# A bf16 bias in three rows, rings of three in the edge stage, and x - 1 on ScalarE, in a graph attention kernel

**Trace summary.** How to read it: one execution, slowest core, us unless ns; L and a number is a source line. 1 busy time by engine, 2 the same in 40 slices (tenths; PEclk the granted TensorE clock), 3 DMA queues, 4 the chain that set the end, 5 groups by cost and what they waited for, 6 DMA issues and landing times. The chain is left out here.

```text
span 5417.6 us, 76249 instructions
## 1 busy us (share of the span) xinstructions
PE 3362.9 (62%) x17766; PEld 2489.8 (46%) x17767; DVE 3637.0 (67%) x8271; ACT 2352.5 (43%) x8913; POOL 3359.0 (62%) x3149
## 2 busy tenths in 40 slices
PE   6774377777777777777777777534565555546430
PEld 2332255555555555555555555424454444545330
DVE  9787588888888888888888888588122222222228
ACT  2331166666666666666666666616121212112100
POOL 3332466666666666666666666257677777777760
PEclk8776688988888888888988888765777777878755
DMA  4332565555555565666555555356211121212155
GB/s 141 109 109 76 111 154 154 155 155 150 153 152 156 154 156 153 154 153 154 154 151 150 154 155 154 77 140 177 64 40 38 37 41 37 41 33 43 35 154 166
DMA packets 568230, 641.33 MB, mean 118 GB/s; under 512 B 170899, under 2 KB 492358, under 8 KB 568007
## 3 DMA queue, kind: packets, MB, share of 16 engines
q1 hardware_dynamic: 406295, 350.18, 23.1%
q0 software_dynamic: 124224, 251.64, 20.9%
q10 hardware_dynamic: 37488, 37.50, 2.1%
HBM read 485.78 MB, written 153.20 MB: 118 GB/s over the span
## 5 line engine op out<-in xcount | busy, mean ns | idle before, releaser
L1143 POOL DMA_INDIRECT gnn_row<-xlx,gnn_rec x1764 | 1888.6, 1071 | 1025.3 <-issue 676.2
L1293 ACT ACTIVATE gnn_row<-gnn_row 128x64 f32<-128x64 f32 x7056 | 1726.8, 343 | 0.0
L1957 POOL DMA_INDIRECT gate_tg<-tab,gate_idx x1075 | 1053.6, 980 | 329.0 <-issue 327.4
L1200 PE MATMUL gnn_pa<-gnn_row,gnn_hot 128*128 128x281 f32 x3528 | 1032.2, 440 | 25.6 <-ACT gnn_row L1293 18.9
L1999 PE MATMUL gate_pU<-xr_ab,gate_w 128*128 x1600 | 419.3, 422 | 622.6 <-ACT gate_hid L2049 601.2
L1200 PEld LDWEIGHTS gnn_pa<-gnn_row,gnn_hot 128*128 128x128 f32 x3528 | 705.0, 211 | 208.7 <-ACT gnn_row L1293 32.0
L1186 PE MATMUL gnn_pz<-xr_ab,gnn_hot_t 128*128 x3528 | 756.1, 300 | 0.0
L1999 PEld LDWEIGHTS gate_pU<-xr_ab,gate_w 128*128 128x128 f32 x1600 | 341.5, 215 | 688.1 <-ACT gate_hid L2049 610.9
L861 DVE TENSOR_TENSOR gnn_z<-gnn_pz,gnn_row 128x512 f32<-128x512 f32 x882 | 598.1, 678 | 0.1
L866 DVE SCALAR_TENSOR_TENSOR gnn_z<-gnn_z,gnn_att 128x512 f32<-128x512 f32 x882 | 596.7, 677 | 0.0
L871 DVE TENSOR_REDUCE gnn_lg<-gnn_z 128x8 f32<-128x512 f32 x882 | 592.8, 672 | 0.0
(11 more groups left out here) (382 smaller groups left out, 4483.4 us busy)
## 6 DMA issues: line engine op xcount, KB each, us to landing
acc<-gnn_cur SPq DMA_DIRECT2D x441, 140.5 KB, 4.3
gnn_low<-g_low SPq DMA_DIRECT2D x441, 128.0 KB, 4.4
gnn_stk<-stack SPq DMA_DIRECT2D x441, 96.0 KB
gnn_row<-xlx,gnn_rec POOLq DMA_INDIRECT x1764
z<-gate_z ACTq DMA_DIRECT2D x100, 256.0 KB, 2.2
mix_z<-z SPq DMA_DIRECT2D x100, 256.0 KB, 6.9
stack<-front_cut SPq DMA_DIRECT2D x25, 768.0 KB, 4.6
gate_tg<-tab,gate_idx POOLq DMA_INDIRECT x1075
```

Of the source, the lines that this page charges most:

```text
L1143: pool.indirect_dma_start(out=row[:, S * par + G * j + t, 0:WL], out_offset=None, in_=xlx_d, in_offset=bass.IndirectOffsetOnAxis(ap=rec[:, ...
L1200: last = nc.tensor.matmul(pa[g][:, 0:RW], hot[:, g, t, :], row[:, S * par + G * j + t, :], start=(t == 0), stop=(t == G - 1))
L1293: last = nc.scalar.activation(row[:, at, cols], row[:, at, cols], ACT.Copy, scale=row[:, at, D + h:D + h + 1])
L1957: pool.indirect_dma_start(out=tg[:, u, w * TW:(w + 1) * TW], out_offset=None, in_=tab_d, in_offset=bass.IndirectOffsetOnAxis(ap=idx[:, u, ...
```

**Timings so far.**

| what | value |
|---|---|
| median of 3 runs | 5440.33 us (5419.65 to 5441.33) |
| the profiled execution: its time, its span | 5419.47 us, 5417.6 us |
| granted TensorE clock, mean | 0.797 of full |
| busy share: TensorE, VectorE, ScalarE, GpSimd | 62%, 67%, 43%, 62% |
| HBM traffic | 118 GB/s over the span |

**Reference program.**

```python
# the layer of the front, edge and node stages; x is normalized first
x_l = (x @ W_l + b_l).reshape(N, H, C)
x_r = (x @ W_r + b_r).reshape(N, H, C)
e = x_l[src] + x_r[dst] + (ea @ W_e).reshape(-1, H, C)
e = where(e > 0, e, 0.2 * e)
logits = einsum('ehc,hc->eh', e, att)
a = exp(logits - segment_max(logits, dst)[dst])
alpha = a / segment_sum(a, dst)[dst]
out = segment_sum(x_l[src] * alpha[..., None], dst)
out = out.reshape(N, H * C) + x @ W_res + bias
x = x + elu(out)            # elu: the x - 1 of the node stage enters here
# the second layer: router (softmax attention over edges), top 2 of 4 experts
x = x + ffn(layernorm(x))
```

**Modification.** Front stage: the bias is split into three bf16 rows (high part, high part of what is left, rest) by four operations on VectorE, a small DMA puts the three rows on three partitions, and the matmul that adds it is bf16 with three rows of ones. Edge stage: `stk` and `hot_t` get a third buffer, block n of a cycle of 14 uses place n % 3, and the waits that guard a refill go back to the block that used the place last. Since 14 is not a multiple of 3, the first two blocks of a cycle still wait for the block two before, the third for the one five before, and the other eleven for the one three before. Node stage: x - 1 moves from GpSimd to ScalarE, one step ahead of its use.

```diff
-        ones = s.sb("ones", [1, P])
+        left_bias = s.sb("left_bias", [1, WT])
+        bias3 = s.sb("bias3", [1, 3, WT], BF16)
+        biases = s.sb("biases", [3, WT], BF16)
+        ones = s.sb("ones", [3, P], BF16)
...
+                    step(v, nc.vector.tensor_copy(bias3[:, 0, :], high(bias[:, :])))
+                    step(v, tt(left_bias[:, :], bias[:, :], high(bias[:, :]), ALU.subtract))
+                    nc.vector.tensor_copy(bias3[:, 1, :], high(left_bias[:, :]))
+                    tt(bias3[:, 2, :], left_bias[:, :], high(left_bias[:, :]), ALU.subtract).then_inc(bias_split, 1)
...
-                    nc.tensor.matmul(bank, ones[:, :], bias[:, at], start=True, stop=False)
+                    nc.tensor.matmul(bank, ones[:, :], biases[:, at], start=True, stop=False)
...
+            pe.wait_ge(bias_here, 16)
...
+            sp.wait_ge(bias_split, 1)
+            sp.dma_start(biases[:, :], bias3[:, :, :]).then_inc(bias_here, 16)
...
-        stk = s.sb("stk", [P, 2, BE], BF16)
-        hot_t = s.sb("hot_t", [P, 2, BE], BF16)
+        stk = s.sb("stk", [P, 3, BE], BF16)
+        hot_t = s.sb("hot_t", [P, 3, BE], BF16)
...
+        PLACES = [n % 3 for n in range(2 * PPS)]
+
+        def place(par, j):
+
+            return PLACES[PPS * par + j]
+
+        def freed_by(par, j, b):
+
+            n = PPS * par + j
+            ago = next(d for d in range(1, 2 * PPS) if PLACES[(n - d) % (2 * PPS)] == PLACES[n])
+            return half(multiplied, 2 * (j - ago) + 1, b)
...
             def low_hot(b, par, j):
 
-                g = slot(par, j)
+                g = place(par, j)
                 v.wait_ge(low_here[j], (b + 1) * 16)
-                wait(v, *half(multiplied, 2 * j - 3, b))
+                wait(v, *freed_by(par, j, b))
...
             def load_stack(b, par, j, at):
 
-                g = slot(par, j)
-                wait(sp, *half(multiplied, 2 * j - 3, b))
+                g = place(par, j)
+                wait(sp, *freed_by(par, j, b))
                 sp.sem_inc(ticks_sp, 1)
-                if j == 2:
+                if j == next(n for n in range(1, PPS) if place(par, n) == place(par, 0)):
...
-                return nc.tensor.matmul(pl[:, to:to + H], stk[:, slot(par, q // 2), at:at + P], we[:, D:WL],
+                return nc.tensor.matmul(pl[:, to:to + H], stk[:, place(par, q // 2), at:at + P], we[:, D:WL],
...
             def front(b, par, q, window):
...
-                g = slot(par, j)
+                g = place(par, j)
...
+        minus = s.sb("minus", [P, 1])
...
+            step(v, nc.vector.memset(minus[:, :], -1.0))
...
-                pool.wait_ge(xx_here[i % R], 16 * (i // R + 1))
-                nc.gpsimd.tensor_scalar(xx[:, i % R, :, :], xx[:, i % R, :, :], -1.0, None, ALU.add).then_inc(lowered, 1)
...
+            def lower(i):
+                act.wait_ge(xx_here[i % R], 16 * (i // R + 1))
+                nc.scalar.activation(xx[:, i % R, :, :], xx[:, i % R, :, :], ACT.Identity, bias=minus[:, 0:1])\
+                    .then_inc(lowered, 1)
+
             weigh(0)
+            lower(0)
             for i in range(STEPS + LATE + 1):
                 if i + 1 < STEPS:
                     weigh(i + 1)
+                    lower(i + 1)
```

More of the change, by code:

```diff
@@ L167, in front @@
             s.sem(n) for n in ("rows_ready", "crossed", "lifted", "cols_ready", "returned", "taken", "listed"))
-        consts, dests, ident_here, eps_set, low, low_out = (
-            s.sem(n) for n in ("consts", "dests", "ident_here", "eps_set", "low", "low_out"))
+        consts, dests, ident_here, eps_set, low, low_out, bias_split, bias_here = (
+            s.sem(n) for n in ("consts", "dests", "ident_here", "eps_set", "low", "low_out", "bias_split", "bias_here"))
         stats, aggr, rooted, inverted, normed, turned, copied, products, evicted = (
```

**Predicted.** The prediction took VectorE to set the pace of the edge stage, about 2,850 of 5,440 us. It summed 5440 - 160 (edge) - 20 (node) - 6 (front) = 5254 and predicted 5255 us, range 5195 to 5345.

**Outcome.** The kernel now needs 4.7% less time.

| what | before | after |
|---|---|---|
| median | 5434.03 us (4 runs, 5419.65 to 5441.33) | 5178.82 us (4 runs, 5173.88 to 5181.50) |
| ratio, 95% interval | | 0.9532 (0.9509 to 0.9556) |
| the profiled execution: its time, its span | 5419.47, 5417.6 us | 5177.24, 5175.4 us |
| granted TensorE clock, mean | 0.797 | 0.816 |

The kernel is 255 us faster by the medians. The range of the prediction began at 5195 us, so the time lies 16 us outside it, on the fast side.

The account below looks back on a forecast made before the run.

Parts of the forecast that it names:

- The front stage: Front stage: bf16 bias products save about 30 us of TensorE, the split costs VectorE about 4 us; counted minus 6 us.
- the price: Front stage: an fp32 bias product of 512 columns costs 0.78 us, in bf16 a guessed half, over 50 of them.
- the path: Front stage: VectorE's sort sets the end and sees only a little of the roughly 30 us saved on TensorE.
- The edge stage: Edge stage: a third place removes VectorE's one-hot wait, 3.4 us a round, 214 us over 63 rounds; three quarters counted, minus 160 us.
- The quarter: Edge stage: only three quarters of the 214 us counted, as VectorE still needs TensorE's result one step later, among other reasons.
- The clock: Edge stage: after stretches where TensorE waits it runs at a lower clock, so not all of the 214 us stays gone.
- The node stage: Node stage: GpSimd loses x - 1, 1.93 us in each of 25 steps; 0.8 us a step counted, minus 20 us.
- The rival that did not come: Edge stage: earlier digit transfers make gathers 15% longer, GpSimd needs 46.7 us a round, time near 5,510 us; slower 0.03.
- GpSimd's bound: Edge stage: gathers of 1.45 us apiece with issue time take 40.6 us a round, so little more than 4.6 us can be won.

**Why the prediction was wrong: the front stage's product priced at half, and its path misread.**

The kernel went from 5434 to 5179 us, ratio 0.9532 (0.9509 to 0.9556); 5255 us were forecast, with a range from 5195 to 5345. The main cause is the third buffer of the two rings in the edge stage: with both rings back at two places, and all else as changed, the kernel took 5328 us, 150 more. The front stage put back alone cost 31 us, x - 1 put back on GpSimd alone cost 20. The direction and the stages were forecast right, the size was not. The sum of the forecast was minus 186 us, and the two profiles differ by 242: 22 us more than forecast in the front stage, 21 in the edge stage, and 13 in stages to which the forecast gave nothing.

- **The front stage, forecast minus 6 us, measured minus 28.** This is the step that failed. With the front alone undone the kernel took 31 us more, and the stage ended at 490.9 us instead of 460.4. There were two errors. First, the price: the forecast took 0.78 us, the mean of the row of the long fp32 bias product between 50 and 450 us, as the cost of one product, halved it for bf16, and came to 30 us of TensorE. There are 50 such products and 100 instructions in the whole trace, so one product costs two. Here is the view of its line before (long, then short), and of the changed kernel's:

```profile
L343 PE MATMUL front_pA<-front_bias,front_ones x100: 587/692/1217, 36.7 to 484.3; 1*128 1x512 f32 x100
L343 PE MATMUL front_pB<-front_bias,front_ones x100: 377/482/797, 42.4 to 488.9; 1*128 1x260 f32 x100
```

```profile
L350 PE MATMUL front_pA<-front_biases,front_ones x50: 384/385/604, 39.5 to 450.8; 3*128 3x512 bf16 x50
L350 PE MATMUL front_pB<-front_biases,front_ones x50: 279/279/394, 43.3 to 453.0; 3*128 3x260 bf16 x50
```

  The groups by line from 0 to 500 us give the busy time of all 50 products, before and after:

```profile
L343 PE MATMUL front_pA<-front_bias,front_ones 1*128 1x512 f32 x100 | 71.6, 803 | 29.2 <-ACT front_yT L392 29.2
...
L343 PE MATMUL front_pB<-front_bias,front_ones 1*128 1x260 f32 x100 | 41.8, 503 | 0.0
```

```profile
L350 PE MATMUL front_pA<-front_biases,front_ones 3*128 3x512 bf16 x50 | 22.1, 441 | 24.7 <-ACT front_yT L400 24.7
...
L350 PE MATMUL front_pB<-front_biases,front_ones 3*128 3x260 bf16 x50 | 14.7, 293 | 0.0
```

  They took 113.4 us of TensorE before and 36.8 after: 77 us less, where the forecast said 30. The Trainium skill, "FP8 and Floating Point Precision", section TensorE Precision Notes, says that true fp32 takes four passes through the array; the medians of the trace, 2 x 692 against 385 ns for the same 512 columns, give a ratio of 3.6. The 400 products with the weights behind them, which nobody edited, took 24 us less as well (208.2 to 184.0 us); no run tested why.

  Second, the path: the forecast took VectorE's sort to set the end of the stage and to see little of what TensorE does. But in the part with transposes VectorE and TensorE wait for each other. Between 30 and 500 us of the kernel before (DVEq is VectorE's sequencer):

```profile
PE front_pS L351 <- DVEq L246: 69.6, 7, 11.4
DVE front_rows L228 <- PE front_pS L357: 48.1, 6, 15.3
```

  So a product that TensorE runs ahead of a transpose can lie on the path. VectorE's wait there fell from 48.1 to 18.6 us, and the stage ended 28 us earlier; with the front undone the wait was 43.8 us.
- **The edge stage, forecast minus 160 us, measured minus 181.** The argument was that a third place takes away VectorE's wait for a free one-hot buffer, 214 us in all, and that a quarter of this would come back as other waits. The wait did go, from 178.6 to 25.2 us in 2,400. The quarter was a guess, and how good it was depends on the kernel compared with: against the kernel before 181 of 214 us stayed gone (85%), against the changed kernel with both rings back at two places 156 (73%). That kernel and the kernel before have the same edge stage, and some 20 of the 25 us between them lie in rounds of more than 45.1 us, of which one has 17 in 61 and the other 32. What the argument missed is that the two rings depend on each other: it named TensorE's wait for the digits, but priced VectorE's wait alone. With three places for the one-hots alone the stage gained 50 us, with three for the digits alone 40, with both 156. With only the first, TensorE still waits 154 us in 2,400 for digits, and VectorE's waits ahead of the sums and of the add grow by 90 us. With only the second, VectorE still stands 156 us ahead of the one-hot.
- **The clock.** The forecast named a lower clock of TensorE after its waits as a reason for a smaller gain. It worked for the change: with both waits gone the mean granted clock in the edge stage was 0.91, where it was 0.88 in the kernel before, 0.87 with both rings back at two places, and 0.86 or 0.87 with either ring alone. It is not the whole gain. Among rounds with a granted clock of 0.86 to 0.90 one took 44.5 us with both rings at two places and 42.5 with both at three. The long rounds are gone too: of 61 rounds the kernel with both rings at two places has 17 above 45.1 us, one of them 47.8 us at a clock of 0.79, the kernel with three places for the digits alone has none, and the changed kernel has none above 43.2. Cause and effect between clock and waits were not separated.
- **The node stage, forecast minus 20 us, measured minus 20.** The mechanism was right, the exact number partly luck: the 0.8 us a step was not worked out from a row. The forecast took the 2.1 us of VectorE's x + elu for a wait at a port shared with GpSimd. With x - 1 put back on GpSimd the kernel took 20 us more, and the median of the operation went from 0.69 to 2.45 us. The median fell by 1.76 us and the step only by 0.8: with x - 1 on ScalarE the 25 operations took 34.5 us less in all (18.0 for 52.5), and 15 us came back as VectorE's wait for ScalarE's elu (25.2 us for 10.2). The timeline of the kernel before shows the overlap (start us, us, engine):

```profile
3686.38 1.96 POOL L1664 TENSOR_SCALAR after_xx<-after_xx 128x512 f32<-128x512 f32 x1
...
3687.68 2.45 DVE L1540 SCALAR_TENSOR_TENSOR after_x<-after_o,after_r 128x512 f32<-128x512 f32 x1 [0.45 <-ACT after_o L1697]
...
3688.33 1.26 POOL L1667 TENSOR_TENSOR after_t<-after_t,after_res 128x512 f32<-128x512 f32 x1
```

  VectorE's operation starts inside GpSimd's x - 1, stays through the addition behind it, which ends at 3689.59, and ends 0.54 us later. The Trainium skill, "SBUF — State Buffer", section Who interferes with whom, says that a VectorE instruction with two SBUF inputs contends with a GpSimd instruction that reads SBUF; by that rule, the trace agrees.
- **The rival that did not come.** The forecast feared that earlier transfers of the digits would make each gather 15% longer. A gather took 1,071 ns before and 1,074 after. GpSimd's bound of 40.6 us a round, its 28 gathers with their issue time, was not reached either: the round is 42.3 us.
- **The rest.** The list of pairs ran 5 us and the stages behind the node steps 8 us shorter, without any edit there; no run tested why. The medians differ by 13 us more than the profiled executions, as the one of before, 5419 us, lies at the low end of its runs. In a second set of runs the kernel before had a median of 5410 us, 24 us under the first, so the 255 us hold to some 25 us.

What limits the edge stage now is only argued. VectorE is busy for 92% of it, so at most some 3 of the 42.3 us of a round are idle; TensorE waits 199 us in 2,400 for ScalarE's weighed rows; and a fourth place that took away VectorE's last 25 us ahead of the one-hot left the stage at 2662 us.

**What to carry to other kernels.**

When two engines each wait on buffers that the same release frees, price the pair: here widening the one-hot ring alone gained 50 us, the digit ring alone 40, both 156. Count instructions against the products of the source before a row's mean is used as a price: the fp32 product was two instructions, so the price was half of the cost. When two profiles of the same stage differ, time its rounds one by one: two kernels with the same edge stage differed by 25 us, and some 20 of them lay in rounds that ran long. And ask whether an engine that "sets the end" also waits for the other at each hand-over; if they alternate, the other's work counts too.

**What the runs showed of the hardware.**

An operation of VectorE with two inputs in SBUF stayed through two operations of GpSimd in a row (2.45 us, where it took 0.69 without x - 1 on GpSimd), and a tiny one paid as much: the 128x10 operation of the node stage had a median of 2,216 ns before, with a shortest of 171. With x - 1 on ScalarE its median was 170.

```profile
L1559 DVE SCALAR_TENSOR_TENSOR after_nm<-after_mv,after_sd x5: 171/2216/2331, 3663.3 to 3777.2; 128x10 f32<-128x10 f32 x5
```

It goes the other way too. With x - 1 on ScalarE, GpSimd's addition of 128x512, 1,256 ns before, had a median of 1,674 ns:

```profile
L1689 POOL TENSOR_TENSOR after_t<-after_t,after_res x25: 1263/1674/1751, 3408.4 to 3531.3; 128x512 f32<-128x512 f32 x25
```

One that starts inside an operation of VectorE with two SBUF inputs takes 1.70 us, and one that starts with none running takes 1.26 (changed kernel):

```profile
3469.75 1.26 POOL L1689 TENSOR_TENSOR after_t<-after_t,after_res 128x512 f32<-128x512 f32 x1 [1.73 <-ACT after_t L1713]
...
3475.57 0.68 DVE L1557 SCALAR_TENSOR_TENSOR after_r<-after_o,after_xx 128x512 f32<-128x512 f32 x1
3475.67 1.70 POOL L1689 TENSOR_TENSOR after_t<-after_t,after_res 128x512 f32<-128x512 f32 x1 [2.30 <-ACT after_t L1713]
```

An fp32 matmul of this kernel shows as two MATMUL records: 100 for the 50 bias products of each width, of 692 ns in the median at 512 columns, against 50 records of 385 ns in bf16.
